# Issuing a group's eight row scatters in three parts instead of one run

## What was changed

For units 0 to 12 (of 16) the eight indirect DMAs of a unit are issued in three parts: three at place 24, three at place 26 behind a wait for the count of TensorE's PV half at place 28 of the same group, and two at place 2 of the next group. For that the schedule also looks at the tasks of unit b - 4. Units 13 to 15 keep the run of eight.

```diff
-        tables = [(of_c(c), by) for c, by in ((b - 3, 0), (b - 2, PLACES)) if c >= 0]
+        tables = [(of_c(c), by) for c, by in ((b - 4, -PLACES), (b - 3, 0), (b - 2, PLACES)) if c >= 0]
...
-        def scatter(c):
-
-            wait(s_slot, c + 1)
-            wait(s_xn2, 2 * c + 2)
-            for t in range(2):
-                for j in range(K):
-                    at = slot_now[:, c % 2, t, j:j + 1]
-                    pool.indirect_dma_start(XS, bass.IndirectOffsetOnAxis(ap=at, axis=0), xn2[:, c % 2, t],
-                                             None).then_inc(s_sct[c % 2], 16)
+        def scatter(c, lo=0, hi=2 * K):
+            if lo == 0:
+                wait(s_slot, c + 1)
+                wait(s_xn2, 2 * c + 2)
+            for t, j in [(n // K, n % K) for n in range(lo, hi)]:
+                at = slot_now[:, c % 2, t, j:j + 1]
+                pool.indirect_dma_start(XS, bass.IndirectOffsetOnAxis(ap=at, axis=0), xn2[:, c % 2, t],
+                                         None).then_inc(s_sct[c % 2], 16)
+
+        def scatter_behind_pv(c, lo, hi):
+
+            wait(s_pv, 16 * (c + 3) + 6)
+            scatter(c, lo, hi)
...
             at = places_of(c)
+            scatters = {at["scatter"]: [lambda: scatter(c)]}
+            if c < NU - 3:
+                scatters = {at["scatter"]: [lambda: scatter(c, 0, 3)], 26: [lambda: scatter_behind_pv(c, 3, 6)],
+                            34: [lambda: scatter(c, 6, 2 * K)]}
             return {at["residual"]: [lambda: residual(c)],
                     at["norm"]: [lambda: rstd(c, mv2, rs2, s_mv2, s_rst2, s_rstd2), lambda: norm2(c, 0), lambda: norm2(c, 1)],
-                    at["slots"]: [lambda: slots(c)], at["scatter"]: [lambda: scatter(c)]}
+                    at["slots"]: [lambda: slots(c)]} | scatters
```

## The program it belongs to

```python
x = x + attention(layernorm(x))            # softmax(q k^T) v, mixed with a memory read
h = layernorm(x)
scores = sigmoid(h @ router_w.T)
_, topk_idx = top_k(scores + e_bias, 4)
topk_w = take_along_axis(scores, topk_idx) / sum
for e in range(16):                        # c is zero where the expert is not chosen
    g, u = split(h @ gate_up[e].T)
    acc += c[:, e, None] * ((silu(g) * u) @ down[e].T)
x = x + acc + shared_expert(h)
```

## Where the time went without the edit

| what | value |
|---|---|
| median of 3 executions | 2041.22 us (2036.62 to 2049.85) |
| profiled execution: its own time / its span | 2045.52 us / 2043.7 us |
| busy: TensorE, VectorE, ScalarE, GpSimd | 94%, 50%, 48%, 45% of the span |
| mean granted TensorE clock | 0.962 |
| scatter DMAs (L587) | 128, 1005 ns of GpSimd each |
| chain that ended last | PE 80%, DVE 6%, ACT 5%, DMA 3%, another core or an unknown queue 3% |

### One profiled run, no edit

One profiled execution on the slowest core, in us unless ns is written; L12 is line 12 of the kernel. 1 busy time (PEld: TensorE's weight loads), 2 busy tenths in 40 slices (PEclk: granted clock), 3 DMA queues, 4 the chain that ended last, 5 costly groups with the idle time before them and its releaser, 6 DMA issues.

```text
span 2043.7 us, 34932 instructions
## 1 busy us (share of the span) xinstructions
PE 1912.7 (94%) x9240; PEld 984.1 (48%) x9241; DVE 1019.5 (50%) x1989; ACT 981.3 (48%) x1919; POOL 925.2 (45%) x1131
## 2 busy tenths in 40 slices
PE   6799999989989999999988899999999999999996
PEld 5444444444444444444433255555555555555552
DVE  4677777677677767767777525121222222121212
ACT  3267666667566656756666643223232333332230
POOL 3533565666566556656524454133333333333333
PEclk9899998999999999999989999999999999999998
DMA  6413342433334343333324479677777777777779
GB/s 188 123 51 83 79 120 77 142 97 96 115 110 124 85 142 98 89 111 113 102 82 145 155 266 364 173 141 143 142 141 142 140 144 141 143 141 143 141 157 208
DMA packets 158487, 275.60 MB, mean 135 GB/s; under 512 B 28640, under 2 KB 64736, under 8 KB 155552
## 3 DMA queue, kind: packets, MB, share of 16 engines
q0 software_dynamic: 41392, 106.96, 25.7%
q1 hardware_dynamic: 108688, 147.61, 25.4%
q10 hardware_dynamic: 8288, 19.58, 2.7%
HBM read 143.55 MB, written 136.27 MB: 137 GB/s over the span
## 4 chain that ended last, share of the span: by engine, by line
PE 80%; DVE 6%; ACT 5%; DMA 3%; another core or an unknown queue 3%; issue 2%; POOL 1%; SPq 0%; DVEq 0%; POOLq 0%; ACTq 0%
PE ps_gu L1894 22%; PE ps_pv L1201 10%; PE ps_exp L1188 9%; PE ps_max L1174 9%; PE ps_y L1913 7%; PE ps_misc L1094 5%; PE ps_y L1917 4%; PE ps_x L1873 4%; DVE mx L964 4%; ACT prob L714 3%; PE ps_misc L1143 1%; PE ps_misc L1108 1%; DMA out<-yt 1%; PE ps_misc L1119 1%
## 5 line engine op out<-in xcount | busy, mean ns | idle before, releaser
L964 DVE TENSOR_REDUCE mx<-ps_max 128x2 f32<-128x1024 f32 x512 | 620.9, 1221 | 217.8 <-PE ps_max L1174 195.8
L714 ACT ACTIVATE prob<-ps_exp 128x512 f32<-128x512 f32 x1024 | 583.3, 597 | 240.4 <-PE ps_exp L1188 148.2
L1188 PE MATMUL ps_exp<-qs,ks 98*128 98x512 bf16 x1024 | 404.0, 398 | 31.9 <-ACT prob L714 25.5
L1894 PE MATMUL ps_gu<-wts_sb,xT 128*128 x1152 | 402.7, 493 | 1.1 <-issue 0.9
L1174 PE MATMUL ps_max<-ks,qs 96*128 96x512 bf16 x1024 | 322.7, 398 | 9.1 <-DVE mx L964 5.0
L1590 POOL DMA_INDIRECT out<-yt,idx x72 | 112.4, 1560 | 466.6 <-ACT yt L1663 459.9
L1894 PEld LDWEIGHTS ps_gu<-wts_sb,xT 128*128 128x128 f32 x1152 | 207.3, 190 | 170.7 <-issue 56.2
L1767 DVE COPY hT<-ps_h 128x384 f32<-128x384 f32 x88 | 49.1, 558 | 467.2 <-PE ps_h L1903 350.8
L1201 PE MATMUL ps_pv<-prob,vs 128*32 128x512 f32 x2048 | 254.6, 611 | 0.0
L1653 ACT ACTIVATE gs<-ps_gu 128x192 f32<-128x192 f32 x176 | 58.3, 331 | 372.2 <-PE ps_gu L1894 335.0
L1188 PEld LDWEIGHTS ps_exp<-qs,ks 98*128 98x128 bf16 x1024 | 101.8, 100 | 220.1 <-ACT prob L714 97.3
(11 more groups left out here) (191 smaller groups left out, 2157.7 us busy)
## 6 DMA issues: line engine op xcount, KB each, us to landing
xt<-rows_by_expert SPq DMA_DIRECT2D x144, 264.5 KB
dnr_sb<-in_dnr SPq DMA_DIRECT2D x144, 128.0 KB
qk_parts<-parts POOLq DMA_DIRECT2D x112, 120.0 KB, 3.5
qs<-qk_parts SPq DMA_DIRECT2D x64, 192.0 KB, 3.0
wts_sb<-in_wts ACTq DMA_DIRECT2D x12, 1024.0 KB, 7.8
x_sb<-in_x SPq DMA_DIRECT2D x16, 512.0 KB, 4.6
qs<-qk_parts SPq DMA_DIRECT2D x64, 128.0 KB, 3.0
x_plus_memory<-am SPq DMA_DIRECT2D x16, 512.0 KB, 5.2
```

Source lines behind the costliest of these rows:

```text
L714: act.activation(prob[:, s, q], ps_exp[:, q % 2], ACT.Exp, scale=SCALE).then_inc(s_exp, 1)
L964: dve.tensor_reduce(mx[:, k % 2, 4 * s + 2 * p:4 * s + 2 * p + 2], ps_max[:, p], AX_X, ALU.max).then_inc(s_maxd, 1)
L1188: pe.matmul(ps_exp[:, q % 2], ks[0:ROWS + MROWS, kk, s * P:(s + 1) * P], qs[0:ROWS + MROWS, kk, q], start=True, stop=True).then_inc(s_sc, 1)
L1894: mm = pe.matmul(ps_gu[:, i, 0:2 * I], xT[:, i, d], w, start=(d == 0), stop=(d == DC - 1))
```

## Forecast, written ahead of the run

TensorE was taken to bound the attention stage but for one hole per group. Eleven groups at 4.0 + 2 - 1 = 5.0 us give 55 us, units 7 and 12 about 2: 1984, taken as 1986 us, range 1966 to 2024.

## Timing with the edit

Change in run time: -3.9%.

| | before | after |
|---|---|---|
| median | 2040.55 us (2036.62 to 2049.85) | 1962.45 us (1959.43 to 1964.42) |
| ratio, with 95% interval | | 0.9614 (0.9593 to 0.9635) |
| span of the profiled execution | 2043.7 us | 1962.4 us |
| start of the first routed expert matmul | 1288.7 us | 1206.9 us |
| mean granted TensorE clock | 0.962 | 0.983 |

A forecast was written before the change was run, and what follows sets the result against it.

The forecast's parts named there:

- TensorE bounds the attention stage but for one hole in each group, bound to the scatters and the PV half.: Attention stage: TensorE's results are held from the PV half until the transfers land; VectorE waits 4.59 us in unit 5's group.
- The hole closes 2.6 us after the start of the last scatter: In unit 5's group the eighth scatter is issued at 664.32 us and VectorE waits until 666.94; likewise in other groups.
- Three scatters ahead of the half leave 1 us of the hole.: Before the PV half: the third scatter starts at 657.9 us, lands at 660.5, so about 1 us of hole stays.
- Of 3.3 us of clock lost, count 2.: After each hole: clock of 0.75 over 13 us loses 3.3 us of full speed, of which 2 are counted.
- About 4 us of waiting in each of eleven groups, and little in unit 7's.: TensorE's waits: eleven sum to 43.7 us, about 4 us each; units 7 and 12 together gain about 2 us.
- One unit's run behind the PV half was harmless, so scatters behind the half are free.: Unit 12's run was issued behind the PV half and TensorE worked on; the next three scatters land by 667.3 us.
- The rival, each part making its own hole, 2082 us.: Any transfer in flight holds TensorE: three holes of 2.6 us, 7.8 against 4.4, over 12 groups; slower by over 1%: 0.06.

The follow-up runs named there:

- a kernel that had no such hole (1970.06 us): Against the changed kernel, units 0 to 11 issue four scatters at place 2 and four at place 11 of the next group; unit 12 keeps eight: 1970.06 us, ratio 0.9641.

## Afterwards

### Why the prediction was wrong in size and right in direction

The main cause of the measured 0.9614: before, GpSimd issued a unit's eight indirect DMAs in one run of 9 us, and a TensorE PV half (16 matmuls, 1.9 us) started in the middle of it. In ten of the eleven groups with a memory read the product that VectorE takes from TensorE behind the half came 4.0 to 4.4 us late. TensorE soon stood still behind VectorE and ScalarE (the hole), and in unit 5's group the granted clock was 0.75 over the 13 us that followed. In the changed kernel these units' runs are of three, three and two, and VectorE's product came on time in all eleven groups. The idle time is gone and so is the low clock, and a group takes 64.75 us in place of 71.71.

It is the long run beside TensorE's work that costs, and it is the indirect DMAs in it. With all eight issued behind that PV half the kernel took 2043.94 us, ratio 1.0012, since the run met the next half. With six in a run at the old place it took 1993.67 us, ratio 0.9763. With eight indirect DMAs of 64-byte rows added at the old place of a kernel that had no such hole (1970.06 us) it took 2048.32 us. With the run's bytes added there as plain stores from the same engine it took 1971.07 us. So neither the bytes, nor the queue's being in use, nor the 512 KB store that starts 0.3 us ahead of the half (moved away: 2044.46 us, ratio 0.9996) makes TensorE's results late.

Point by point:

- *TensorE bounds the attention stage but for one hole in each group, bound to the scatters and the PV half.* Right.
- *The hole closes 2.6 us after the start of the last scatter (one of the indirect DMAs), when the rows have landed.* Right as a distance. It was 2.5 to 2.9 us for VectorE in eight of eleven groups of the kernel before, 2.2 to 2.7 us in ten of eleven with six in a run, and 2.6 to 3.0 us in all eleven with the 64-byte rows. The landing is not what ends it: with six in a run packets of the scatters still moved when VectorE went on, and with the 64-byte rows nothing moved in the last 0.8 us of the wait.
- *Three scatters ahead of the half leave 1 us of the hole.* This step failed, and by the prediction's own rule. For the group of unit 5, in the kernel before's own times, it put the end at 660.5 us and counted the rest of the hole from the half's start at 659.71. But VectorE's product is due only 2.83 us behind the half, at 662.54 us, so an end at 660.5 us leaves nothing. It left nothing: the product came 2.83 us behind the half, and VectorE waited 0.20 us for it. The term was 1 us too much in each of 11 groups.
- *Of 3.3 us of clock lost, count 2.* Mis-sized. Over one group the same matmul records keep TensorE busy for 2.57 us less.
- *About 4 us of waiting in each of eleven groups, and little in unit 7's.* Mis-sized. The eleven waits that sum to 43.7 us hold unit 7's of 0.95 us; the other ten are 4.0 to 4.4 us. In unit 7's group TensorE stood still a second time, for 2.41 us behind ScalarE, and its group fell from 71.49 to 64.76 us like the others. In all the sum had 5.0 us for a group where about 7.0 us were measured, 55 us in place of 77 over 11 groups, and the range ended 3.5 us above the measured median.
- *One unit's run behind the PV half was harmless, so scatters behind the half are free.* True for three of them. The one unit was too little to go by: with all eight behind the half in 13 groups the whole gain was lost again.
- *The rival, each part making its own hole, 2082 us.* It didn't happen. Only in unit 10's group does a part stand across the start of a PV half, with two DMAs ahead and one 0.4 us behind it, and there too the product came 2.83 us behind the half.

One description fits these kernels, as an estimate from their rows: late are the results that are due between about 5 us behind the first indirect DMA's start and about 2.6 us behind the last one's. The first bound comes from the kernel before, where VectorE took a TensorE result on time 4.96 us behind the first start in unit 5's group, and missed one that was due 5.04 us behind it in unit 10's. The last start of a run of three is 2.7 us behind the first, so its 5.3 us leave next to nothing. A run of four leaves up to 6.6 us, and it made one copy 0.5 us late in each of two groups; runs of six leave up to 9.1 us, and of eight up to 11.7 us. The description is not complete: the two late copies beside a run of four came 1.7 us behind its last start, unit 7's results of the kernel before got through in part, and in unit 12's group TensorE worked on through most of the run.

The profile's own rows hid all this, as they show the late PV half with a plain 1.92 us. The Trainium skill, "Perfetto Trace Analysis", section "Tensor Engine Instruction (MATMUL, LD_WEIGHTS)", says that a TensorE row starts when the instruction begins to fetch its operands and that its end is an estimate. By that rule a matmul whose result is late looks finished, and the trace agrees: with all eight behind the half, the next half's rows end 1.92 us after its start, and the copy that needed only its result started 6.56 us after it. Nor do the traces tell whether the matmuls or only the news of their end came late: in unit 5's group TensorE's next two kinds of rows start 1.86 and 2.63 us behind the half before as well as after.

What stays open is the resource. The Trainium skill, "DMA: Bandwidth & Descriptors", section "SWDGE vs HWDGE vs iDMA", has GpSimd write the descriptors of all its DMAs, direct and indirect, to rings in SBUF. That alone can't be it: sixteen plain stores of GpSimd ran across a PV half for 8.64 us and made nothing late. No run separates the reading of the indices from the rows' descriptors. None changes the PV half, whose matmuls write 32 of the 128 PSUM partitions each. With the 64-byte rows a score matmul came late too, so a hole does not need a PV half; whether the half makes it longer was not tried. Why the first 5 us of a run do no harm, and why some results get through later, is open as well.

### What to carry to other kernels

When an engine's wait is ended by nothing the profile can name, line its start and end up against every other event at several offsets. One group that stands differently can mislead: here it seemed to refute the end 2.6 us behind the last scatter, and shorter and shifted runs confirmed it. Count what a change leaves of a wait from the time at which the result was due, as an undisturbed group of the same trace shows it, and not from the start of the work. Look for long runs of indirect DMAs from GpSimd across TensorE work. In runs of two and three they were free, and the gain was 1.6 times the idle time removed, as the clock stayed up. It is the length that counts: six in a run took 1993.67 us, and eight moved behind the PV half took 2043.94 us.

### What the runs showed of the hardware

- An indirect DMA of 128 rows cost GpSimd 0.96 us and was issued every 1.27 us, with rows of 64 bytes as with rows of 2,116. Sixteen plain stores of 128 rows of 1,056 bytes took 8.64 us, 0.54 us each.
- Eight indirect DMAs with 64-byte rows across a PV half made VectorE's product 3.9 us late in unit 6's group (6.72 us in place of 2.83) and 6.5 us late in unit 10's; the bytes of the full rows moved as plain stores across it made it 0.0 us late.
- Such a wait ended 2.2 to 3.0 us behind the start of the last indirect DMA, in runs of six and of eight and with either length of row, apart from groups in which some results got through earlier. It did not end with the last DMA packet.
- After a hole of 4.4 us the granted clock averaged 0.75 over the next 13 us, with single score matmuls at 0.63 us in place of 0.38, so part of that time went at the lower level (1.2 GHz of 2.4). The same stretch without the hole had 1.00.
